# A macaron block (two expert layers around attention): tokens sorted without padding, experts computed on 23 intervals of 16 blocks

**Trace summary.** How to read it: one execution, slowest core, us unless ns; L and a number is a source line. 1 busy time by engine, 2 the same in 40 slices (tenths; PEclk the granted TensorE clock), 3 DMA queues, 4 the chain that set the end, 5 groups by cost and what they waited for, 6 DMA issues and landing times.

```text
span 312.1 us, 5312 instructions
## 1 busy us (share of the span) xinstructions
PE 247.5 (79%) x1351; PEld 159.6 (51%) x1352; DVE 213.1 (68%) x626; ACT 124.7 (40%) x192; POOL 141.5 (45%) x159
## 2 busy tenths in 40 slices
PE   5739698888882999979992995998979897888840
PEld 2304498777881343334331443246544797777840
DVE  4968575555562758599899999988664475555540
ACT  1410233333320059969979186252201343323300
POOL 8263657777773003382801402200003677777750
PEclk9897889999998799999997897699969999999995
DMA  6996112221101300000000001002040212221000
GB/s 185 318 347 261 49 43 64 66 60 59 47 23 43 95 0 0 0 0 2 0 0 0 0 1 56 15 0 67 3 135 17 64 54 65 63 65 49 19 13 0
DMA packets 18675, 18.33 MB, mean 59 GB/s; under 512 B 4021, under 2 KB 16575, under 8 KB 18401
## 3 DMA queue, kind: packets, MB, share of 16 engines
q1 hardware_dynamic: 14976, 11.80, 11.9%
q0 software_dynamic: 3680, 6.31, 7.0%
HBM read 13.64 MB, written 7.21 MB: 67 GB/s over the span
## 4 chain that ended last, share of the span: by engine, by line
PE 25%; DVE 23%; issue 18%; POOL 12%; DMA 9%; ACT 8%; DVEq 1%; SPq 1%; POOLq 0%; ACTq 0%
DMA rows<-pairs,tok_i 6%; POOL rows L431 5%; POOL x_rows L437 4%; POOL out_x L437 4%; PE p_d L905 2%; PE p_b L692 2%; PE p_x L896 2%; PE p_a L770 2%; PE p_b L770 2%; PE p_m L856 2%; DVE vb L1188 2%; DVE num L1215 2%; DVE num L1220 2%; DMA xr<-x_rows 1%; DVE st L999 1%
## 5 line engine op out<-in xcount | busy, mean ns | idle before, releaser
L431 POOL DMA_INDIRECT rows<-pairs,tok_i x46 | 48.2, 1047 | 19.4 <-issue 12.8
L1092 DVE TENSOR_SCALAR hT<-p_a,b_sb 128x128 f32<-128x128 f32 x96 | 27.0, 344 | 32.3 <-PE p_a L770 32.3
L692 PE MATMUL p_b<-ones_b 128*128 128x512 bf16 x135 | 37.4, 441 | 9.7 <-DMA xr<-x_rows 6.1
L555 ACT COPY w_now<-w_sb 128x512 f32 x46 | 28.4, 618 | 27.4 <-issue 19.0
L469 POOL TENSOR_TENSOR imb<-res,w_now 128x2048 f32<-128x2048 f32 x4 | 18.1, 4526 | 45.4 <-DVE cs L1207 45.4
L1092 DVE TENSOR_SCALAR hT<-p_b,b_sb 128x128 f32<-128x128 f32 x88 | 24.8, 344 | 18.4 <-PE p_b L770 18.4
L692 PEld LDWEIGHTS p_b<-ones_b 128*128 128x128 bf16 x135 | 14.8, 113 | 28.9 <-issue 12.5
L437 POOL DMA_INDIRECT x_rows<-res,tok_i x23 | 23.2, 1008 | 11.0 <-issue 5.5
L437 POOL DMA_INDIRECT out_x<-res,tok_i x23 | 23.2, 1007 | 9.9 <-issue 5.5
L770 PE MATMUL p_a<-xsT,w_now 128*128 128x128 f32 x192 | 27.6, 289 | 0.0
L778 PE MATMUL p_y<-w_sb,hT 128*128 x192 | 25.7, 277 | 1.6 <-DVE hT L1092 1.6
(11 more groups left out here) (229 smaller groups left out, 439.0 us busy)
## 6 DMA issues: line engine op xcount, KB each, us to landing
w_sb<-in_w SPq DMA_DIRECT2D x2, 2048.0 KB, 9.2
pairs<-xn SPq DMA_DIRECT2D x8, 256.0 KB, 3.8
pairs<-xr SPq DMA_DIRECT2D x8, 256.0 KB, 4.3
xr<-in_x SPq DMA_DIRECT2D x4, 256.0 KB, 3.6
xr<-x_rows SPq DMA_DIRECT2D x4, 256.0 KB, 3.8
rows<-pairs,tok_i POOLq DMA_INDIRECT x46, 2.8
cw_sb<-in_conv_w SPq DMA_DIRECT2D x1, 512.0 KB, 4.6
b_sb<-in_b SPq DMA_DIRECT2D x1, 512.0 KB, 8.8
```

The costliest lines, as they stand in the source:

```text
L431: g_.indirect_dma_start(out=rows[:, b % RING, :, :].rearrange("p i d -> p (i d)"), out_offset=None, in_=pairs[:, :], in_offset=bass.Indire ...
L555: nc.scalar.copy(w1_now[:, r % 2, :], w1_sb[:, bass.ds(e, 1), :].rearrange("p a h -> p (a h)")).then_inc(w1_ready, 1)
L692: mm(p_b[:, :], ones_b[:, :], ones, start=True, stop=True)
L1092: last = ts(hT[:, r % 2, P * j:P * (j + 1)], p_h[r % 2][:, P * j:P * (j + 1)], b1_sb[:, bass.ds(e, 1), j], 0.0, ALU.add, ALU.max)
```

**Timings so far.**

- time, median of 3 runs: 314.75 us (314.71 to 316.19)
- profiled execution: 313.84 us
- its span in the trace: 312.1 us
- busy: TensorE, VectorE, GpSimd, ScalarE: 247.5, 213.1, 141.5, 124.7 us
- mean granted TensorE clock: 0.92 of full speed
- indirect gathers and scatters: 46 and 46

**Reference program.**

```python
def ffn(x, gate_w, gate_b, w1, b1, w2, b2):      # x (2048, 128), w1 (8, 512, 128), w2 (8, 128, 512)
    top1 = jnp.argmax(x @ gate_w.T + gate_b, axis=-1)
    out = jnp.zeros_like(x)
    for e in range(8):
        h = jax.nn.relu(x @ w1[e].T + b1[e])
        y = h @ w2[e].T + b2[e]
        out = out + jnp.where((top1 == e)[:, None], y, 0.0)
    return out

x = x + 0.5 * ffn(layernorm(x), ...)
x = x + attention(layernorm(x), ...)
x = x + 0.5 * ffn(layernorm(x), ...)
```

**Modification.** Tokens are sorted by expert with no gaps, into 16 blocks of 128. A block can hold tokens of several experts; the seven bounds between experts cut the 16 blocks into 23 intervals (block, expert), and one pass is made for each. A pass computes the whole block with its expert and adds bias and output into the block's row buffer, multiplied by a mask per token: 0.5 for the pass's expert, 0 for others. So there are 16 gathers, all issued first, and 16 scatters; the scatter of block b waits until pass b + 7. The row buffers and xsT have 16 places. Engines read the pass's expert and, on TensorE and VectorE, its block from `exp_i` and `blk_i`. The hardware loops become straight code. Places no longer need the rounded counts, the in_slot comparison is made in two halves, and the warming matmuls ahead of the index matmuls are 10 in place of 18 and 17.

```diff
-NBLK = NT + E - 1
-RING = 6
-LEAD = 3
-TURNS = (NBLK - LEAD) // RING
-TAIL = LEAD + TURNS * RING
+CUTS = E - 1
+NPASS = NT + CUTS
...
-            def blocks(f):
-                b0 = NBLK * f
+            def passes(f):
                 dst = (x1_rows, out)[f]
 
                 def gather(b):
-                    g_.indirect_dma_start(out=rows[:, b % RING, :, :].rearrange("p i d -> p (i d)"), out_offset=None, in_=pairs[:, :],
+                    g_.indirect_dma_start(out=rows[:, b, :, :].rearrange("p i d -> p (i d)"), out_offset=None, in_=pairs[:, :],
                                           in_offset=bass.IndirectOffsetOnAxis(ap=tok_i[:, b:b + 1], axis=0),
-                                          bounds_check=L - 1, oob_is_err=False).then_inc(s_rows[b % RING], 16)
+                                          bounds_check=L - 1, oob_is_err=False).then_inc(s_rows[b], 16)
 
                 def scatter(b):
-                    pool.wait_ge(yb_ready, b + b0 + 1)
+                    pool.wait_ge(yb_ready, NPASS * f + min(b + CUTS, NPASS - 1) + 1)
                     g_.indirect_dma_start(out=dst[:, :], out_offset=bass.IndirectOffsetOnAxis(ap=tok_i[:, b:b + 1], axis=0),
-                                          in_=res[:, b, :], in_offset=None,
+                                          in_=rows[:, b, 1, :], in_offset=None,
                                           bounds_check=L - 1, oob_is_err=False).then_inc(s_scat, 16)
 
                 pool.wait_ge(tok_ready, f + 1)
                 pool.wait_ge(s_pairs, 16 * 2 * NG * (f + 1))
-
-                for b in range(RING):
+                for b in range(NT):
                     gather(b)
-                for b in range(NBLK):
+                for b in range(NT):
                     scatter(b)
-                    if b + RING < NBLK:
-                        gather(b + RING)
...
+            def passes(f):
+                p0, x0 = NPASS * f, NT * f
+
+                def copy_x(b):
+                    act.wait_ge(tx_done, x0 + b + 1)
+                    nc.scalar.copy(xsT[:, b, :], p_xs[b % 2][:, 0:P]).then_inc(xsT_ready, 1)
+
+                def expert(i):
+                    return act.value_load(exp_i[0:1, i:i + 1], min_val=0, max_val=E - 1)
+
+                def copy_w1(i, e):
+                    if p0 + i >= 2:
+                        act.wait_ge(h_done, p0 + i - 1)
+                    nc.scalar.copy(w1_now[:, i % 2, :], w1_sb[:, bass.ds(e, 1), :].rearrange("p a h -> p (a h)")).then_inc(w1_ready, 1)
+
+                act.wait_ge(ids_ready, f + 1)
                 if f == 0:
                     act.wait_ge(s_w1, 16)
-                copy_w1(0, 0)
-                copy_x(0, 0)
-                copy_w1(1, 1)
-                copy_x(1, 1)
-                for b in range(LEAD):
-                    copy_x(b + 2, b + 2)
-                    copy_w1(b + 2, b + 2)
-                with act.Fori(0, TURNS) as t:
-                    for r in range(LEAD, LEAD + RING):
-                        copy_x(t * RING + (r + 2), r + 2)
-                        copy_w1(t * RING + (r + 2), r + 2)
+                act.wait_ge(tok_ready, f + 1)
+                for i in range(NPASS):
+                    e = expert(i)
+                    if i < 2:
+                        copy_w1(i, e)
+                    if i < NT:
+                        copy_x(i)
+                    if i >= 2:
+                        copy_w1(i, e)
...
+                mm(p_m[:, P:2 * P], since[:, :], oh_v, start=True, stop=True)
                 mm(p_m[:, 2 * P:3 * P], ones_b[:, :], oh_v, start=True, stop=True).then_inc(rank_done, 1)
 
             def slot_tokens(f):
 
                 pe.wait_ge(in_blk_ready, 2 * (f + 1))
-                pe.wait_ge(in_slot_ready, f + 1)
                 for n in range(NT):
-                    last = mm(p_c[:, 0:2 * NBLK], in_slot[:, :, n], in_blk[:, n, 0:2, :].rearrange("p i b -> p (i b)"),
+                    if n % (NT // 2) == 0:
+                        pe.wait_ge(in_slot_ready, 2 * f + n // (NT // 2) + 1)
+                    last = mm(p_c[:, 0:2 * NT], in_slot[:, :, n], in_blk[:, n, 0:2, :].rearrange("p i b -> p (i b)"),
                               start=(n == 0), stop=(n == NT - 1))
                 last.then_inc(inv_done, 1)
 
...
+            def passes(f):
+                p0, x0 = NPASS * f, NT * f
+
+                def turn_x(b):
+                    pe.wait_ge(s_rows[b], 16 * (f + 1))
+                    nc.tensor.transpose(p_xs[b % 2][:, 0:P], rows[:, b, 0, :], ident[:, :]).then_inc(tx_done, 1)
+
+                def expert(i):
+                    return pe.value_load(exp_i[0:1, i:i + 1], min_val=0, max_val=E - 1)
+
+                def sorted_block(i):
+                    return pe.value_load(blk_i[0:1, i:i + 1], min_val=0, max_val=NT - 1)
+
+                def hidden(i, b):
+                    pe.wait_ge(xsT_ready, x0 + min(i, NT - 1) + 1)
+                    pe.wait_ge(w1_ready, p0 + i + 1)
                     for j in range(HC):
+                        last = mm(p_h[i % 2][:, P * j:P * (j + 1)], w1_now[:, i % 2, P * j:P * (j + 1)],
+                                  xsT[:, bass.ds(b, 1), :].rearrange("p a n -> p (a n)"), start=True, stop=True)
                     last.then_inc(h_done, 1)
 
+                def expert_out(i, e):
+                    pe.wait_ge(hT_ready, p0 + i + 1)
+                    if p0 + i >= 2:
+                        pe.wait_ge(yb_ready, p0 + i - 1)
                     for j in range(HC):
+                        last = mm(p_ys[i % 2][:, 0:P], hT[:, i % 2, P * j:P * (j + 1)],
                                   w2_sb[:, bass.ds(e, 1), j, :].rearrange("p a d -> p (a d)"),
                                   start=(j == 0), stop=(j == HC - 1))
                     last.then_inc(y_done, 1)
 
                 pe.wait_ge(ids_ready, f + 1)
+                turn_x(0)
+                turn_x(1)
+                hidden(0, sorted_block(0))
                 pe.wait_ge(s_w2, 16)
+                for i in range(NPASS):
+                    e = expert(i)
+                    if i + 1 < NPASS:
+                        b = sorted_block(i + 1)
+                    if i + 2 < NT:
+                        turn_x(i + 2)
+                    if i + 1 < NPASS:
+                        hidden(i + 1, b)
+                    expert_out(i, e)
...
             ranks(0)
-            keep_warm(18)
+            keep_warm(10)
             slot_tokens(0)
...
             ranks(1)
-            keep_warm(17)
+            keep_warm(10)
             slot_tokens(1)
...
-                steps.then(v.tensor_tensor_scan(rt[:, 1, :, :].rearrange("p e n -> p (e n)"),
-                                                first_tile[:, :, :].rearrange("p e n -> p (e n)"),
+                steps.then(v.tensor_tensor_scan(rt[:, 1, :, :].rearrange("p e n -> p (e n)"), ones_n[:, :],
                                                 p_m[:, 2 * P:3 * P], 0.0, ALU.mult, ALU.add))
-                steps.did(tt(rt[:, 0, :, :], rt[:, 1, :, :], TOT, ALU.subtract))
-
-                steps.then(ts(re8[:, 0, :], rt[:, 1, :, NT - 1], 1.0 / P, 0.5 - 1.0 / (2 * P), ALU.mult, ALU.add))
-                steps.did(tt(rt[:, 0, :, :], rt[:, 0, :, :], RANK, ALU.add))
-                steps.then(ts(re8[:, 0, :], re8[:, 0, :], ROUND_POS, ROUND_POS, ALU.add, ALU.subtract))
-                steps.then(v.tensor_tensor_scan(re8[:, 1, :], ones_e[:, :], re8[:, 0, :], 0.0, ALU.mult, ALU.add))
-                steps.then(tt(re8[:, 2, :], re8[:, 1, :], re8[:, 0, :], ALU.subtract))
-                steps.then(stt(rt[:, 0, :, :], each(re8[:, 2, :], NT), float(P), rt[:, 0, :, :], ALU.mult, ALU.add))
+                steps.then(tt(rt[:, 0, :, :], rt[:, 1, :, :], RANK_TOT, ALU.add))
                 steps.then(tt(rt[:, 0, :, :], rt[:, 0, :, :], oh[:, :, :], ALU.mult))
                 steps.then(v.tensor_reduce(mx[:, :], rt[:, 0, :, :].rearrange("p e n -> p n e"), AX.X, ALU.add))
 
                 steps.then(ts(slot_b[:, :], mx[:, :], 1.0 / P, 1.0 / (2 * P) - 0.5, ALU.mult, ALU.add))
                 steps.then(ts(slot_b[:, :], slot_b[:, :], ROUND, ROUND, ALU.add, ALU.subtract))
-                tt(in_blk[:, :, 2, :], each(slot_b[:, :], NBLK), over(blk_no[:, :], NT), ALU.is_equal).then_inc(slot_ready, 1)
+                tt(in_blk[:, :, 2, :], each(slot_b[:, :], NT), over(pass_no[:, 0:NT], NT), ALU.is_equal).then_inc(slot_ready, 1)
                 steps.then(stt(slot_s[:, :], slot_b[:, :], -float(P), mx[:, :], ALU.mult, ALU.add))
-                tt(in_slot, over(slot_s[:, :], P), slot_no[:, :, :], ALU.is_equal).then_inc(in_slot_ready, 1)
-                steps.then(tt(cmp_b[:, :, :], each(blk_no[0:1, :], E), over(re8[0:1, 1, :], NBLK), ALU.is_ge))
-                steps.then(v.tensor_reduce(exp_f[:, :], cmp_b[:, :, :], AX.X, ALU.add))
-                ts(exp_i[:, :], exp_f[:, :], float(E - 1), None, ALU.min).then_inc(ids_ready, 1)
+                for n in (slice(0, NT // 2), slice(NT // 2, NT)):
```

(197 more changed lines are left out.)

6 lines of the change are left out of this document (1 added, 5 removed).

**Forecast.** The prediction took GpSimd's indirect transfers to bound each expert stage. Savings of 8.5 + 8.5 + 1.5 + 2 = 20.5 us, less 2.5 us for what a pass gains, net 18 us, gave 296.5 us, range 291.5 to 303.5.

**Outcome.** New time over old: 1.0635, so slower.

The changed kernel takes 334.6 us (332.6 to 336.7, 4 runs) against 315.5 us; the ratio is 1.0635, 95% interval 1.0581 to 1.0689. It is slower by 6%, where 296.5 us had been forecast. The profiled execution took 333.73 us, its span is 331.9 us, 19.8 us more than before.

What follows compares the result with a forecast made beforehand.

Steps and rivals of the forecast that it cites:

- GpSimd bounds the stages, and the change takes that away: Expert stages: 46 indirect transfers of about 1.33 us fill 61 us each; with fewer, each stage gets 8.5 us shorter.
- Routing gets 1.5 and 2 us shorter: Routing: dropped operations save 1.5 us in the first stage; fewer warming matmuls save 2 us in the second.
- With the rows there in time, a pass takes TensorE's 2.12 us, or 1.9 us without the transpose: Expert stages: 16 passes of 2.12 us and 7 of 1.9 us, plus about 2 us, make 49 us a stage.
- 2.5 us for what a pass gains: Expert passes: second index load on VectorE and TensorE, indexed xsT and in-place accumulation with a wait cost 2.5 us in all.
- The way to a slower kernel: All 46 passes: loads, waits and unrolled code cost over 0.45 us each; 322 us at 0.6 us each; slower, chance 0.04.

**Why the prediction was wrong.**

The main cause of the slower kernel is the second index load, that of the block, in VectorE's stream. It stands behind a wait, where nothing hides it. With that load alone taken out (VectorE given the block of each pass as a constant, the output unchanged) the kernel took 307.9 us instead of 334.6, 2% less than the 314.6 us of the kernel before. The same on TensorE alone gave 332.7 us.

- **GpSimd bounds the stages, and the change takes that away**: right. Before, 46 indirect transfers of 1.33 us filled each stage; now there are 32, and GpSimd idles 77 us for VectorE's sums. The stages were to get 8.5 us shorter each; they went from 58.6 to 70.2 us and from 57.2 to 69.8 us, since the new limit is higher than the old one. One reading was off without harm: the marks taken for the old stage, 37.30 and 94.77 us, are the second block's transpose and the last sum but one. From the first transpose (36.1 us) to the last sum (95.9 us) it is 59.8 us or 2.6 us a block, nearer to GpSimd's 61 us than the 57.5 us that the prediction had.
- **Routing gets 1.5 and 2 us shorter**: right. Rank matmuls to indices took 8.3 and 8.0 us and now take 6.3 us in each stage.
- **With the rows there in time, a pass takes TensorE's 2.12 us, or 1.9 us without the transpose**: this step failed. 2.12 us is TensorE's rate, read from passes in which VectorE, which needed 1.89 us of its own, waited for TensorE. VectorE's own time was never added up for the new pass, and it had only 0.2 us to spare; it came to 2.96 us, 2.9 us in the mean. TensorE's part was sound: with the block known to both engines and the bias left out, it ran passes of 1.96 us and the kernel took 285.4 us.
- **2.5 us for what a pass gains: a second load, an indexed xsT, an accumulation with a wait**: the items were the right ones and the term was far too small, 0.05 us a pass. The load on VectorE measured 26.7 us (0.58 us a pass) and that on TensorE 3.4 us more: 30.1 us together, against 2.5. Leaving out the addition of the bias with its wait as well gave 19.1 us more, but the kernel before had that addition too (0.28 us a block), so only a part of this is new, and no run separates it. With both second loads gone and the bias kept, a pass still took 2.34 us, not 2.12, and the kernel 304.5 us, just above the range.
- **The way to a slower kernel** that the prediction named, over 0.45 us in each pass, is what happened, at 4% chance. It was priced at 322 us for 0.6 us more in each pass; in fact a pass of 2.96 us is 0.84 us over the 2.12 us.

Why a load that cost nothing before costs 0.6 us: both kernels load a register in 0.3 us, and 0.2 us of arithmetic and a check follow. Before, VectorE's sequencer ran ahead and did this beside the bias and the sum; 0.12 us of it showed. A wait for a bias stood ahead of that sum too, but for the bias of the pass before, and it was over 0.5 us before the new bias started. In the changed kernel two passes can add into the same buffer, so the sum waits for the bias issued just ahead of it, and the sequencer stands there until that bias has ended. Both loads then come behind the wait: the first runs beside the sum (its last 0.25 us show), the second has nothing to hide behind. Two runs bear this out, beside the one with the load taken out. With the block's load moved ahead of that wait, and TensorE's two loads set apart, none saved, the kernel took 309.5 us. With the bias and its wait left out and both loads in place it took 307.6 us, 0.59 us a pass less, though bias and wait took only 0.36 us of the chain; TensorE then set the pace, so more may have been freed. The moving was done on both engines at once; that VectorE's part of it gave the gain is inferred from the runs with a known block.

The Trainium skill, "Perfetto Trace Analysis", section "Sequencer Loop", says that the sequencer pushes engine instructions into a queue, and starts executing control instructions itself. This trace agrees: the loads (0.30 us), their arithmetic (0.19 us) and the wait (0.02 us recorded) stand on VectorE's sequencer, and nothing of the engine runs behind them until they are done. The same page, section "Sequencer-only Instruction (DRAIN, etc)", says that the profile shows only such an instruction's execution and not its wait; here too the wait ahead of the sum is a record of 0.02 us behind the end of the bias.

**What to carry to other kernels.**

When a limit is taken away, price the whole cycle of every engine for one pass of the new code, sequencer records included: a rate read while another engine was the limit holds only for the work that was then done. Look also at what each wait asks for: the same line in the code cost nothing while it asked for work one pass old, and held the sequencer once it asked for the operation just issued, as adding in place made it do. A register load showed 0.12 us here where the sequencer ran ahead, and 0.6 us behind such a wait, so put loads ahead of the wait.

**What the runs showed of the hardware that was not expected.**

- A register load with its address arithmetic and check holds VectorE's sequencer for about 0.6 us, and TensorE's for nearly as long (0.30, 0.15 and 0.02 us), more than the record of one 128x128 ReLU on VectorE (0.34 us).
- TensorE's idle time of 0.8 us before each pass, put down to "issue", looked like a limit of its own just under VectorE's (estimated at 2.93 against 2.95 us before the runs). It was not: when VectorE's load went, TensorE's pass fell to 2.34 us, and the idle time to 0.3 or 0.4 us, with its own loads unchanged. How the idle time came about is not shown.
- Two nearly equal limits lay under the first: TensorE's 2.34 us (at times 2.42) with two loads, and VectorE's 2.34 us with one load and the bias. Once VectorE had one load, taking TensorE's second load away gave 3.4 us; with the bias gone as well, 19.1 us more.
